# Cross-attention: filling a scratch table with neutral rows in 30 pieces inside the loop instead of 8 transfers ahead of it

### Which function is being tuned?

```python
x = x + _L0_xattn_ref(_layernorm(x), ctx_512, ctx_512, Wq, bq, Wk, bk, Wv, bv, Wo, bo)   # 16 heads of 32
x = x + _L0_attn_ref(_layernorm(x), w_qkv, b_qkv, w_proj, b_proj)                        # self-attention
x = x + _L0_ffn_ref(_layernorm(x), router_w, router_b, wq, bq, wk, bk, wv, bv, wo, bo)   # 4 experts, top 2

def _L0_xattn_ref(q, k, v, Wq, bq, Wk, bk, Wv, bv, Wo, bo):
    qh = (q @ Wq + bq).reshape(B, LQ, HEADS, D_K).transpose(0, 2, 1, 3)
    kh = (k @ Wk + bk).reshape(B, LKV, HEADS, D_K).transpose(0, 2, 1, 3)
    vh = (v @ Wv + bv).reshape(B, LKV, HEADS, D_K).transpose(0, 2, 1, 3)
    attn = jax.nn.softmax(jnp.einsum('bhqd,bhkd->bhqk', qh, kh) * scale, axis=-1)
    out = jnp.einsum('bhqk,bhkd->bhqd', attn, vh)
    return out.transpose(0, 2, 1, 3).reshape(B, LQ, D_MODEL) @ Wo + bo
```

### What does the change do?

The fill leaves its place ahead of the first exponentials. Each of the 30 tiles in the loop now writes one piece of 600 rows (120 partitions by 5), 1.3 MB, at the end of its second slot in ScalarE's stream. The table grows from 17,984 to 18,000 rows, so that the pieces are alike. The wait for the transfers at the end of the phase counts 30 instead of 8. Data, layout of the rows and the queue stay as they were.

```diff
+FILL_P = 120
+FILL = FILL_P * -(-REGIONS // (FILL_P * (TILES - 2)))
...
             act.wait_ge(s_pad, 4)
-            for k in range(4):
-                lo = k * (REGIONS // 4)
-                for a, b in ((lo, lo + 4480), (lo + 4480, lo + REGIONS // 4)):
-                    rows = min(P, b - a)
-                    act.dma_start(comp_d[a:b].rearrange("(k p) c -> p k c", p=rows),
-                                  bc_mid(pad[0:rows], (b - a) // rows)).then_inc(s_pad_out, 16)
             exps(0, 0, range(HG), first=True)
+
+            def fill(n):
+                act.dma_start(comp_d[bass.ds(n * FILL, FILL)].rearrange("(k p) c -> p k c", p=FILL_P),
+                              bc_mid(pad[0:FILL_P], FILL // FILL_P)).then_inc(s_pad_out, 16)
...
                 if make_keys:
                     keys(p + 1, 2, nb)
                     keys(p + 1, 3, nb)
+                if j == 1 and not first and not last:
+                    fill(i - 1)
 
             tiles(act, slot)
             output_hi(TILES - 1)
-            act.wait_ge(s_pad_out, 8 * 16)
+            act.wait_ge(s_pad_out, 16 * (TILES - 2))
...
-    comp_d = nc.dram_tensor("rows_scratch", (REGIONS, ROW), F32).ap()
+    comp_d = nc.dram_tensor("rows_scratch", (FILL * (TILES - 2), ROW), F32).ap()
```

### What did one profiled run look like?

One profiled execution on the slowest core, in us unless ns is written; L12 is line 12 of the kernel. 1 busy time (PEld: TensorE's weight loads), 2 busy tenths in 40 slices (PEclk: granted clock), 3 DMA queues, 4 the chain that ended last, 5 costly groups with the idle time before them and its releaser, 6 DMA issues. The chain is left out here.

```text
span 3339.9 us, 102905 instructions
## 1 busy us (share of the span) xinstructions
PE 3090.4 (93%) x40987; PEld 2519.2 (75%) x40987; DVE 1919.1 (57%) x3873; ACT 1606.4 (48%) x3283; POOL 1596.2 (48%) x1233
## 2 busy tenths in 40 slices
PE   7709999999999999779999968999999999999997
PEld 6607777777777777558778857888888888888886
DVE  6204554545445445346666655767676767776775
ACT  3205454455455454322222216666666666666663
POOL 1002222222222222155565454777777777777774
PEclk9859999999999999889999979999999999999998
DMA  4492211211121121111322227666666666666661
GB/s 164 152 400 80 64 55 57 62 58 57 58 61 57 58 62 57 68 53 52 111 74 72 77 96 254 201 203 216 218 199 210 221 214 204 211 220 216 213 205 64
DMA packets 279581, 448.66 MB, mean 134 GB/s; under 512 B 94979, under 2 KB 160644, under 8 KB 260614
## 3 DMA queue, kind: packets, MB, share of 16 engines
q1 hardware_dynamic: 240070, 341.59, 32.1%
q0 software_dynamic: 16320, 51.40, 4.1%
q10 hardware_dynamic: 22912, 51.72, 4.1%
HBM read 328.52 MB, written 119.22 MB: 134 GB/s over the span
## 5 line engine op out<-in xcount | busy, mean ns | idle before, releaser
L2167 POOL TENSOR_TENSOR e_w<-e_raw,e_w 128x1024 fp32r<-128x1024 f32 x272 | 650.2, 2408 | 180.9 <-ACT e_w L2455 179.2
L2254 PE MATMUL e_bank_k<-e_xt,e_w 128*128 128x256 f32 x3360 | 467.4, 289 | 3.2 <-DVE e_xt L2671 1.6
L2254 PEld LDWEIGHTS e_bank_k<-e_xt,e_w 128*128 128x128 f32 x3360 | 421.2, 190 | 18.1 <-ACT e_y L2463 6.9
L630 PE MATMUL c_bank_k<-c_cth,c_wk 128*128 128x512 f32 x1536 | 415.0, 412 | 0.8 <-DVE c_vend L923 0.8
L630 PE MATMUL c_bank_k<-c_wv,c_cth 128*128 128x512 f32 x1536 | 414.2, 411 | 0.0
L791 ACT ACTIVATE c_probs<-c_bank_s,c_negmax 128x257 f32<-128x257 f32 x512 | 236.7, 473 | 332.1 <-DVE c_negmax L877 240.4
L871 DVE COPY c_v<-c_bank_k 128x512 f32<-128x512 f32 x256 | 176.9, 691 | 292.6 <-PE c_bank_k L630 290.6
L630 PEld LDWEIGHTS c_bank_k<-c_cth,c_wk 128*128 128x128 f32 x1536 | 271.2, 190 | 81.9 <-issue 26.4
L630 PEld LDWEIGHTS c_bank_k<-c_wv,c_cth 128*128 128x128 f32 x1536 | 269.3, 188 | 81.2 <-issue 26.1
L580 POOL TENSOR_TENSOR c_tail<-c_vl,c_probs 128x128 f32<-128x128 f32 x128 | 52.3, 408 | 551.6 <-ACT c_probs L791 551.6
L2512 ACT ACTIVATE e_ex<-e_ex 128x512 f32<-128x512 f32 x280 | 176.3, 631 | 265.1 <-DVE e_ex L2680 264.9
(11 more groups left out here) (254 smaller groups left out, 5784.2 us busy)
## 6 DMA issues: line engine op xcount, KB each, us to landing
e_raw<-w SPq DMA_DIRECT2D x140, 1024.0 KB, 7.1
rows_scratch<-c_pad ACTq DMA_DIRECT2D x4, 9520.0 KB, 32.8
e_vw<-values_scratch SPq DMA_DIRECT2D x140, 256.0 KB, 3.0
c_ct<-ctx_t SPq DMA_DIRECT2D x128, 256.0 KB, 3.1
e_xr<-rows_scratch SPq DMA_DIRECT2D x35, 512.0 KB, 9.0
values_scratch<-e_vs SPq DMA_DIRECT2D x70, 256.0 KB, 2.1
e_bo<-bias_o SPq DMA_DIRECT2D x35, 256.0 KB
n_x<-x SPq DMA_DIRECT2D x8, 1024.0 KB, 5.4
```

Of the source, the lines that this page charges most:

```text
L630: last = nc.tensor.matmul(bank_k[k][:], lhs, rhs, start=(c == 0 and q == 0), stop=(c == CC - 1 and q == 2))
L2167: nc.gpsimd.tensor_tensor(w[m][1][part], raw[m][part], w[m][0][part].bitcast(F32), ALU.subtract).then_inc(s_w_split, 1)
L2254: last = nc.tensor.matmul(bank_k[bank][:, part * NB:(part + 1) * NB], w[m][a][:, c, g * P:(g + 1) * P], xt[d][:, c, :], start=(c == 0 and ...
```

### How fast was the old version?

| | |
|---|---|
| time, median of 3 runs | 3339.43 us (3334.24 to 3342.98) |
| the profiled execution's own time | 3341.65 us |
| its span in the profile | 3339.9 us |
| fill of `rows_scratch` | 4 transfers of 9520 KB and 4 of 34 KB |
| 150 to 165 us | TensorE busy 11.80 of 15 us, DMA 241 GB/s |
| 165 to 240 us | no engine computes but for one 0.56 us instruction of VectorE, DMA about 400 GB/s |
| 380 to 700 us | TensorE busy 320 of 320 us, ScalarE 159.98, DMA engines 0.19 busy, 58 GB/s |

### Faster or slower?

Run time went down by 2.6%.

The changed kernel takes 3250.29 us (3242.31 to 3254.47, 4 runs) against 3336.84 us for the kernel before (3328.74 to 3342.98, 4 runs): a ratio of 0.9739, 95% interval 0.971 to 0.9769, 86.6 us less by the medians. The profiled execution has a span of 3240.6 us.

The account below looks back on a forecast made before the run. TensorE stalls from about 162 to 252 us because eight transfer issues hold ScalarE's queue ahead of the first exponentials. 3339.4 - 87.5 (stall) - 2.5 (clock restart) + 1 (loop issues) = 3250 us, range 3241 to 3262 us.

Parts of the forecast that it names:

- 87.5 us off the path: Start of the phase: first softmax exponential begins near 162.4 instead of 249.86 us, once the eight transfers no longer precede it.
- 2 to 3 us of TensorE time back: Start of the phase: TensorE's restart at the lower clock (0.50 until 255 us, 0.91 until 270) goes as well.
- About 0.65 us to issue a piece: Loop, end of second slot: issuing 600 rows on ScalarE takes about 0.65 us, fits 3.32 us idle, costs TensorE nothing.
- About 3.3 us for the transfer of a piece: Loop: each 1.3 MB transfer takes some 3.3 us at 400 GB/s, with the DMA engines busy a fifth of the time.
- The loads are made a pair or more ahead: Loop: the transfers of the pieces fall among loads made a pair or more ahead.
- 1 us given back in the loop: Loop: allowance of 1 us in all for the 30 issues on ScalarE and their transfers.
- The way to a slower kernel: Loop: issues of 3.1 us, gap absorbing none, give back 94 us: about 3344 us; unlikely (slower by over 0.3%: 0.01).

### Why was the prediction right, and which of its terms were off?

The main cause, shown: the eight transfers held ScalarE's in-order stream, not the chip. The first issue, of 9.5 MB, took 0.45 us; the second, of only 34 KB, took 20.4 us behind it. So an issue into a filling queue lasts until most of what lies ahead has been moved: the second ended 20.9 us after the first had begun, and the first transfer landed at 29.1 us. The eight issues took 94 us in all, and the first softmax exponentials, which stood behind them, started at 249.86 us although VectorE had their first row maximum at 162.3. After the change they start at 162.04 us. That is 87.8 us earlier, where the medians differ by 86.6 us and the two profiles, at the last residual sum of cross-attention, by 88.9. Three runs pin it down. With the 30 small pieces put back to back at the old place, an issue took 3.37 us instead of 0.336 and the kernel 3343.94 us. With the eight old transfers on SyncE's queue the exponentials came at 160.9 us, in the midst of a full DMA, but SyncE's stream was held for 94.3 us, TensorE waited 74.2 us for its next queries, and the kernel took 3324.03 us. With one transfer of 9.5 MB added at the old place of the changed kernel, issued in 0.436 us, the kernel took 3244.71 us.

The steps of the prediction, one by one:

- *87.5 us off the path, from the stalled start of the first exponential back to the row maximum.* Right: 87.8 us, of which 0.4 us is only that the phase ran that much earlier in this execution (VectorE began the row maxima at 161.52 instead of 161.94 us).
- *2 to 3 us of TensorE time back, since it would not restart at the lower clock.* In the profile of the changed kernel it was 1.0 us (from the first exponential to the first residual sum 51.0 us before, 50.0 us after). The step forgot that TensorE still waits for the first exponentials. It idles for 2.65 us in place of 90, and the granted clock falls to 0.50 all the same, between about 165 and 169 us. But the clock need not fall there. In the run with pieces six times as large, whose first piece is written only behind this stretch, TensorE also waited 2.65 us, the clock stayed at 1.00, and the same stretch took 48.4 us: 2.5 us less than before the change. So the size was right for a start without the lower clock; that there would be such a start was not sure.
- *About 0.65 us to issue a piece, hidden in an idle stretch of 3.32 us.* The hiding was right, the size too high: 0.336 us, and it lies over a running exponential. The row of 3.32 us stands behind the fourth slot of a tile; behind the second, where the piece goes, the stretch was 3.22 us.
- *About 3.3 us for the transfer of a piece, at 400 GB/s.* Wrong by more than twice: 8.6 us from issue to landing. The 400 GB/s belong to transfers of 128 partitions alone on the engines. The same pieces alone move 375 GB/s; among the small loads of the phase the engines move 199 to 275 GB/s in the 2 us windows of one tile. It cost nothing: the load of the next queries is issued at 617.75 us, 7.2 us behind the piece at 610.53, when the piece is nearly through.
- *The loads are made a pair or more ahead.* Not all: the next queries are loaded only 6.8 us before TensorE needs them (issued at 617.75, used at 624.56 us). With pieces of 1.3 MB that was enough.
- *1 us given back in the loop.* None was: 1103.8 us before and 1103.7 us after for 31 tiles. With pieces six times as large the kernel took 3629.6 us, by waits of about 11 us a tile for the queries and the lower clock behind them (0.89 granted on the mean from 300 to 1200 us), and not by ScalarE, whose issues stayed at 0.336 us. The margin that the prediction took for granted is there for 1.3 MB and not for 7.8 MB; where between them it ends wasn't tried.
- *The way to a slower kernel: issues in the loop as long as before, 3.1 us each.* That price is real, 3.37 us, when the pieces stand back to back. It does not arise at one piece every 36 us, since the piece before has landed after 8.6 us.

The size of the gain, 89.0 us forecast, is that of the profiles, 88.9, because the two small terms, 2.5 us saved and 1 us given back, were both too large and nearly cancelled. That the total of 3250 us met 3250.29 to a third of a microsecond is luck: the runs of the changed kernel lie between 3242.31 and 3254.47 us, and the sum set out from 3339.4 us, where the kernel before had a median of 3336.84 us in four runs and of 3335.19 in 14 others.

The Trainium skill, "DMA: Bandwidth & Descriptors", section "Issuing engines are not separate DMA queues", says that the transfers of all issuing engines share the same 16 DMA engines, and that using several issuers saves only the time to initiate a transfer, usually small beside the transfer. The sharing agrees with the runs: a full DMA stood at 397 to 401 GB/s whichever engine issued, and pieces of 7.8 MB from ScalarE's queue delayed the loads from SyncE's by about 11 us a tile. The time to initiate was small only in an empty queue (0.336 to 0.436 us); in a filling one it was nearly that of the transfers, 94 us for eight transfers of 39 MB in all, and here the measurement decides.

What stays open: the expert stage, whose code no run changed, took between 1320.9 and 1332.5 us in the six profiles (1332.5 before, 1321.8 after). It is 10.7 us of the difference between the two profiles. The three profiles with the fill in the loop have 1320.9 to 1323.7 us there and the other three 1328.9 to 1332.5, which looks like an effect of the change; but the medians don't show it. They differ by 86.6 us, less than the 88.9 us that cross-attention gained in the profiles, so I give none of it to the change. Also open is what the queue's limit counts: a single transfer of 4480 rows was taken at once, while of the pieces of 600 rows the third already waited, 2.25 us.

### What carries over to other kernels?

An issue that costs a third of a microsecond in an empty queue can cost about as long as the transfer ahead of it takes in a filling one, and everything behind it in the engine's stream waits too; look for "issue" as the releaser of a long idle time of the issuing engine. Bulk writes that nobody needs soon belong in pieces inside a loop with DMA time to spare, spaced so that each is drained before the next. Size the piece by the load with the shortest lead. Here a piece that landed 8.4 us after its issue, with that load issued 7.2 us behind it, cost nothing, and one that kept the DMA engines busy for most of a tile cost 11 us a tile and a restart. Reckon with the rate that the loop's mixed traffic gives and not with that of a lone large transfer.

### What did the runs show that I had not expected?

- An issue with an address from the loop's register took 0.336 us, less than the 0.55 us of the 1 MB store of 512 rows in the norm phase. The register's move (0.029 us) is not a cost here.
- Transfers over 120 partitions ran at 375 GB/s, over 128 at 400.
- DMA engines at a share of 0.94 moved 216 GB/s with the fill mixed with small loads, and 400 GB/s with large writes alone: a share near one tells that they are occupied, not how much they move.
- A wait of 2.65 us was followed by about 4 us at the lower clock, which began only after TensorE was at work again (1.00 until 164 us, 0.50 from 166 to 168). In the run with SyncE's transfers a wait of 2.58 us at the same place left the clock at 1.00, and so did one of 2.65 us in the run with pieces six times as large. So such a short wait costs a restart, here about 1.6 us (50.0 against 48.4 us for the same stretch), in some executions and not in others.
